# Sigmoid autoencoder on one core: the sixth tile's middle 2010 output columns move from GpSimd's DMA queue to ScalarE's

## The chip, the cores and the metric

The kernel runs on one core of one Trainium2 chip. The metric is the device time in microseconds (us) of one execution. The core's five engines each follow a stream of instructions of their own, and its 16 DMA engines carry every transfer between HBM and the on-chip memory, whichever engine issued it.

## The reference

`x` is 1024 x 10202, `w` is 10202 x 32, `b` has 32 entries, all float32. The output `y` has the shape of `x`:

```
h = sigmoid(x @ w + b)      # 1024 x 32
y = sigmoid(h @ w.T)        # 1024 x 10202
```

Reading `x` is 41.8 MB and writing `y` is 41.8 MB. The arithmetic is small beside the movement, but `x` comes with its rows on the partitions, and to sum over its columns TensorE must first turn every 128 x 128 block of it.

## The kernel before

The 1024 rows are 8 tiles (0 to 7) of 128 rows. The 10202 columns are 5 chunks (0 to 4) of 2048 columns, the last of which starts at column 8154 and so overlaps the one before it by 38 columns. `x_sb` and `y_sb` hold two tiles each, for even and odd tiles ("parity").

TensorE works chunk by chunk. In one chunk step it turns the 16 blocks of a chunk of tile t into PSUM (L403), adds the chunk before it into the sum for `h` (L410), and makes the logits of a chunk of an earlier tile (L428). VectorE copies the turned blocks out of PSUM (L332), and ScalarE turns logits into `y_sb` with two sigmoids of 128 x 1024 for each chunk (L277). The decoding of a tile runs one tile behind its encoding, so tile 5's `y` is made while tile 6 and the first chunk of tile 7 are turned.

Transfers of a tile are cut in two moves (L39 `MOVES = [0, 3]`): chunks 0 to 2 (6144 columns, 3072 KB) and the other 4058 columns (2029 KB). Three engines issue them:

- SyncE (L166 `load`) issues the loads of `x`: move k of tile t + 2 goes out as soon as move k of tile t has been turned. The last two, for tile 7, are issued at L168 like all the others.
- ScalarE (L245 `store`) issues the stores of `y` behind the first sigmoid of the next chunk. A tile's first move goes out once its chunk 2 is done, its second move once its chunk 4 is done. Tiles 0 and 6 store chunk 0 by itself (L250).
- GpSimd (L236 to L241) issues, for the tiles in `WIDE_TILES`, the 2010 columns 6144 to 8153 (`WIDE_COLS`). They are complete with chunk 3, so this store does not wait for chunk 4. ScalarE then stores only the last 2048 columns in the second move (L256, L257).

GpSimd's part for one tile is four transfers: a tiny one of `AHEAD[n]` rows from `x` into a scratch tensor (L237, issued ahead of the wait), the store of rows 0 to 125 (L239), another tiny one of `BETWEEN[n]` rows (L240), and the store of rows 126 and 127 (L241). The tiny ones have no use for the result.
Buffers are used again under these waits: the sigmoids of tile t wait for the stores of tile t - 2 that read the same columns (L264 to L269). For a tile behind one of `WIDE_TILES` these are ScalarE's second move and GpSimd's two stores. At the end SyncE waits for every store, and for GpSimd's tiny transfers (L194 to L202).

ScalarE's last stores are those of tile 6 (chunk 0; chunks 1 and 2; the second move) and of tile 7 (first move, second move). Tile 7's logits and sigmoids run alone at the end, alternating between two PSUM regions.

Of the kernel before, what the change touches and what calls it, by code (L numbers as in the profile page):

```python
# [5 lines left out]
def rec_autoencoder(nc: bass.Bass, x: bass.AP, w: bass.AP, b: bass.AP, y: bass.AP):  # L6
# [17 lines left out]
    P = 128  # L24
# [18 lines left out]

    WIDE_TILES = [3, 5]
    WIDE_ROWS = 126
    AHEAD = [5, 6]
    BETWEEN = [11, 10]
    WIDE_COLS = slice(MOVES[1] * CHUNK, V - CHUNK)  # L50
    HALF = (WIDE_COLS.stop - WIDE_COLS.start) // 2
    assert WIDE_COLS.start + 2 * HALF == WIDE_COLS.stop and WIDE_ROWS % 14 == 0  # L52
    assert all((AHEAD[n] + 14 + BETWEEN[n] + P - WIDE_ROWS) % 16 == 0 for n in range(2))  # L53
    assert all(t % 2 for t in WIDE_TILES)

    W_ORDER = [0, CHUNKS - 1, 1, 2, 3]
# [25 lines left out]
    with ctx:  # L82
# [6 lines left out]
        def sem(name):  # L89
            return ctx.enter_context(nc.semaphore(name))  # L90
# [44 lines left out]
        probs_ready = sem("probs_ready")  # L135
        wide_stored = [sem(f"wide_stored{n}") for n in range(len(WIDE_TILES))]
        rest_stored = [sem(f"rest_stored{n}") for n in range(len(WIDE_TILES))]
        moved_ahead = [sem(f"moved_ahead{n}") for n in range(len(WIDE_TILES))]
        moved_between = [sem(f"moved_between{n}") for n in range(len(WIDE_TILES))]

# [13 lines left out]
        def probs_done(t, c):  # L154

            return PROBS_FIRST + EVACS * (CHUNKS * t + c + 1)
# [8 lines left out]
        def _(sp):  # L165
# [30 lines left out]
            for each in stored:  # L196
                sp.wait_ge(each, 16 * TILES // 2)
            for n in range(len(WIDE_TILES)):
                sp.wait_ge(wide_stored[n], 16)
# [5 lines left out]
        def _(pool):  # L205
# [7 lines left out]
            def move_few(rows, col):  # L213

                return nc.gpsimd.dma_start(spare[0:rows, col:col + 8].rearrange("p (a b) -> p a b", b=4)[:, :, 0:2],  # L215
                                           x_tiles[0, 0:rows, 0:8].rearrange("p (a b) -> p a b", b=4)[:, :, 0:2])

            def store_rows(t, rows):
                return nc.gpsimd.dma_start(y_tiles[t, rows, WIDE_COLS], y_sb[rows, t % 2, WIDE_COLS],  # L219
                                           max_dma_last_dim=4 * HALF)  # L220
# [15 lines left out]
            for n, t in enumerate(WIDE_TILES):  # L236
                move_few(AHEAD[n], 16 * n).then_inc(moved_ahead[n], 16)  # L237
                pool.wait_ge(probs_ready, probs_done(t, CHUNKS - 2))
                store_rows(t, slice(0, WIDE_ROWS)).then_inc(wide_stored[n], 16)  # L239
                move_few(BETWEEN[n], 16 * n + 8).then_inc(moved_between[n], 16)  # L240
                store_rows(t, slice(WIDE_ROWS, P)).then_inc(rest_stored[n], 16)  # L241
# [262 lines left out]
```

## Time and profile before

| | us |
|---|---|
| median of 3 runs | 207.18 |
| lowest and highest of them | 206.86, 208.4 |
| the profiled execution, its own time | 207.49 |
| the profiled execution, span from first to last instruction | 205.7 |

The profiled execution's time is 1.8 us more than its span, which is what lies around the instructions, and 0.3 us more than the median. Times in the views are counted from the start of the span. The DMA share of a view is the mean over the 16 DMA engines; in short stretches a transfer's whole packet is booked where it starts, so shares over 1 stand beside shares that are too low. "Issue to landing" is the time from the issue of a transfer to the arrival of its last part.

### The profile page before, as it was taken

Reading aid. Unit: us, or ns where it says so; the run is one execution under the profiler, and the core shown is the slowest. Engines: PE = TensorE matmul, PEld = TensorE weight load, DVE = VectorE, ACT = ScalarE, POOL = GpSimd, SP = SyncE. Lnnn points to the kernel's source line nnn. Section 1 sums busy time; section 2 is a strip of 40 time slices with the busy share of each in tenths; the row PEclk is TensorE's granted clock in tenths of the full one; section 3 lists DMA queues with packets and bytes.
Section 4 is the critical chain, followed back from the end, with each engine's and each line's share of the span. In section 5 each row is a group of like instructions: output and inputs, shape, how many; then the busy total and the mean of one; then the engine's idle time right before and its main releaser. Section 6 shows DMA issues by size and latency. Waiting matters only on the chain.

```text
span 205.7 us, 5503 instructions
## 1 busy us (share of the span) xinstructions
PE 179.9 (87%) x2272; PEld 129.9 (63%) x2272; DVE 107.1 (52%) x177; ACT 80.9 (39%) x91; POOL 7.2 (3%) x20
## 2 busy tenths in 40 slices
PE   7884999999999999999999999799996999968200
PEld 6764877677776777767777767577766776712000
DVE  0796996446665556654566545466643564400000
ACT  3000003354533465334553445525333433469800
POOL 5000000000000000000001300000003000000000
PEclk9999999999999999999999999999997999988855
DMA  6999999999999999999999999999999999998896
GB/s 221 421 405 433 438 432 449 380 438 435 418 431 445 420 454 408 421 442 447 420 419 436 430 421 434 410 374 452 435 428 417 418 411 423 387 427 379 363 423 287
DMA packets 6688, 85.00 MB, mean 413 GB/s; under 512 B 920, under 2 KB 920, under 8 KB 1944
## 3 DMA queue, kind: packets, MB, share of 16 engines
q1 hardware_dynamic: 3568, 43.10, 49.8%
q10 hardware_dynamic: 2600, 39.73, 45.5%
q0 software_dynamic: 512, 2.06, 2.8%
q8 instruction: 5, 0.08, 0.2%
q14 instruction: 3, 0.02, 0.0%
HBM read 43.10 MB, written 41.79 MB: 413 GB/s over the span
## 4 chain that ended last, share of the span: by engine, by line
PE 59%; DMA 24%; ACT 5%; issue 3%; DVE 2%; SPq 1%; ACTq 0%; DVEq 0%
PE work_ps L403 29%; DMA x_sb<-in_r_x_dram 24%; PE logit_ps L428 14%; PE work_ps L410 13%; ACT y_sb L277 4%; PE work_ps L418 1%; DVE turned L332 1%; PE work_ps L428 1%; SPq L172 1%; DVE w_cols L342 1%; SPq L184 0%; SPq L183 0%; SPq L181 0%; ACT h_sb L290 0%; DVE quarters L338 0%
## 5 line engine op out<-in xcount | busy, mean ns | idle before, releaser
L332 DVE COPY turned<-work_ps 128x512 f32<-128x512 f32 x160 | 99.5, 683 | 69.2 <-PE work_ps L403 69.0
L403 PEld LDWEIGHTS work_ps<-ident,x_sb 128*128 128x128 f32 x640 | 79.6, 196 | 33.3 <-issue 28.1
L403 PE MATMUL work_ps<-ident,x_sb 128*128 128x128 f32 x640 | 90.6, 291 | 7.2 <-DMA x_sb<-in_r_x_dram 7.0
L277 ACT ACTIVATE y_sb<-logit_ps 128x1024 f32<-128x1024 f32 x74 | 71.7, 1022 | 63.7 <-PE logit_ps L428 63.7
L428 PE MATMUL logit_ps<-w_cols,h_sb 32*128 32x512 f32 x296 | 43.1, 652 | 1.9 <-ACT y_sb L277 1.9
L410 PE MATMUL work_ps<-turned,w_sb 128*32 128x128 f32 x1280 | 43.2, 276 | 0.0
L410 PEld LDWEIGHTS work_ps<-turned,w_sb 128*32 128x32 f32 x1280 | 32.5, 109 | 5.6 <-issue 1.1
L290 ACT ACTIVATE h_sb<-work_ps,bias 128x128 f32<-128x128 f32 x8 | 2.9, 368 | 47.2 <-PE work_ps L418 47.2
L428 PEld LDWEIGHTS logit_ps<-w_cols,h_sb 32*128 32x128 f32 x296 | 11.8, 186 | 11.1 <-issue 6.7
L219 POOL DMA_DIRECT2D out_dram<-y_sb x4 | 2.7, 671 | 149.7 <-ACT y_sb L277 149.7
L418 PEld LDWEIGHTS work_ps<-quarters,same_d 128*128 128x128 f32 x16 | 2.4, 188 | 6.0 <-DVE quarters L338 5.2
L277 ACT ACTIVATE y_sb<-work_ps 128x1024 f32<-128x1024 f32 x6 | 5.9, 1051 | 0.3 <-PE work_ps L428 0.3
L428 PE MATMUL work_ps<-w_cols,h_sb 32*128 32x512 f32 x24 | 4.2, 770 | 1.4 <-ACT y_sb L277 0.9
L342 DVE STREAM_TRANSPOSE w_cols<-w_sb 128x512 f32<-128x512 f32 x5 | 5.2, 1031 | 0.4 <-DMA w_sb<-in_L_rec_w_dram 0.4
L464 PE MATMUL work_ps<-ident 128*128 128x128 f32 x16 | 3.7, 424 | 1.5 <-POOL ident L223 1.5
L418 PE MATMUL work_ps<-quarters,same_d 128*128 128x128 f32 x16 | 3.9, 326 | 0.4 <-DVE quarters L338 0.4
L464 PEld LDWEIGHTS work_ps<-ident 128*128 128x128 f32 x16 | 3.3, 228 | 1.5 <-POOL ident L223 1.5
L338 DVE COPY quarters<-work_ps 128x128 f32<-128x128 f32 x8 | 2.3, 292 | 3.0 <-PE work_ps L410 2.4
L428 PEld LDWEIGHTS work_ps<-w_cols,h_sb 32*128 32x128 f32 x24 | 1.0, 184 | 3.9 <-ACT y_sb L277 3.2
L215 POOL DMA_DIRECT2D spare<-in_r_x_dram x4 | 2.4, 592 | 0.3 <-issue 0.3
L306 ACT ACT_TABLE_LOAD x1 | 1.3, 1283 | 2.7 <-issue 2.7
L229 POOL TENSOR_SCALAR_AFFINE_SELECT same_d<-same_d 128x128 f32<-128x128 f32 x4 | 1.2, 308 | 0.6
(14 smaller groups left out, 2.3 us busy)
## 6 DMA issues: line engine op xcount, KB each, us to landing
x_sb<-in_r_x_dram SPq DMA_DIRECT2D x6, 3072.0 KB, 26.6
out_dram<-y_sb ACTq DMA_DIRECT2D x6, 3072.0 KB, 23.1
x_sb<-in_r_x_dram SPq DMA_DIRECT2D x7, 2029.0 KB, 26.8
out_dram<-y_sb ACTq DMA_DIRECT2D x6, 2029.0 KB, 20.0
x_sb<-in_r_x_dram SPq DMA_DIRECT2D x5, 1024.0 KB, 9.8
out_dram<-y_sb ACTq DMA_DIRECT2D x4, 1024.0 KB, 13.4
out_dram<-y_sb ACTq DMA_DIRECT2D x2, 2048.0 KB, 12.0
x_sb<-in_r_x_dram SPq DMA_DIRECT2D x1, 2048.0 KB, 22.3
```

Of the source, the lines that this page charges most:

```text
L215: return nc.gpsimd.dma_start(spare[0:rows, col:col + 8].rearrange("p (a b) -> p a b", b=4)[:, :, 0:2], x_tiles[0, 0:rows, 0:8].rearrange(" ...
L219: return nc.gpsimd.dma_start(y_tiles[t, rows, WIDE_COLS], y_sb[rows, t % 2, WIDE_COLS], max_dma_last_dim=4 * HALF)
L277: nc.scalar.activation(cols[:, e * per:(e + 1) * per, :], logits[:, e * per * BANK:(e + 1) * per * BANK].rearrange("p (g v) -> p g v", v=B ...
L290: nc.scalar.activation(h_sb[:, parity, :], sum_ps[:, P:2 * P], ACT.Sigmoid, bias=bias[:, 0:1]).then_inc(h_ready, 1)
L332: nc.vector.tensor_copy(turned[:, slot, :], bank[:, :]).then_inc(round_copied, 1)
L338: nc.vector.tensor_copy(quarters[:, :], sum_ps[:, 0:P]).then_inc(quarters_copied, 1)
L342: nc.vector.transpose(w_cols[:, c, :].rearrange("k (i m) -> k m i", i=D), w_sb[:, c, :, :]).then_inc(w_cols_ready, 1)
L403: ins = nc.tensor.transpose(bank[:, j * P:(j + 1) * P], blocks[:, m, :], ident[:, :])
L410: ins = nc.tensor.matmul(sum_ps[j * D:(j + 1) * D, 0:P], w_sb[:, c, r % CHUNK_ROUNDS * ROUND + j, :], turned[:, (parity * ROUNDS + r) % TU ...
L418: nc.tensor.matmul(sum_ps[:, P:2 * P], same_d[:, :], quarters[:, :], start=True, stop=True).then_inc(sum_ready, 1)
L428: ins = nc.tensor.matmul(logits[:, g * BANK:(g + 1) * BANK], h_sb[at, parity, :], w_cols[at, c, :], start=True, stop=True)
L464: nc.tensor.transpose(turn_ps[0][:, 0:P], ident[:, :], ident[:, :])
```

## The change

Tile 5 (the sixth) leaves `WIDE_TILES`, and the lists that go with it lose their second entry:

```diff
-    WIDE_TILES = [3, 5]
+    WIDE_TILES = [3]
     WIDE_ROWS = 126
-    AHEAD = [5, 6]
-    BETWEEN = [11, 10]
+    AHEAD = [5]
+    BETWEEN = [11]
...
-    assert all((AHEAD[n] + 14 + BETWEEN[n] + P - WIDE_ROWS) % 16 == 0 for n in range(2))
+    assert all((AHEAD[n] + 14 + BETWEEN[n] + P - WIDE_ROWS) % 16 == 0 for n in range(len(WIDE_TILES)))
```

GpSimd stores the 2010 columns of tile 3 as before and does nothing for tile 5. ScalarE's second move of tile 5 grows from the last 2048 columns to all 4058. Four semaphores go, and with them two waits of ScalarE ahead of tile 7's chunk 3 and four of SyncE at the end.

## Rows read from the trace of the kernel before

**Rows 1.** The page: busy time of the engines.

```profile
PE 179.9 (87%) x2272; PEld 129.9 (63%) x2272; DVE 107.1 (52%) x177; ACT 80.9 (39%) x91; POOL 7.2 (3%) x20
```

**Rows 2.** The page: granted clock, DMA share and rate in 40 slices.

```profile
PEclk9999999999999999999999999999997999988855
DMA  6999999999999999999999999999999999998896
...
DMA packets 6688, 85.00 MB, mean 413 GB/s; under 512 B 920, under 2 KB 920, under 8 KB 1944
```

**Rows 3.** Chain of waits, from 120 us on: start, us, what.

```profile
121.30 34.75 DMA x_sb<-in_r_x_dram
...
185.40 0.36 ACT y_sb L277
...
191.82 2.91 ACT y_sb L277 x3
```

**Rows 4.** Timeline of PE, turning a chunk: start, us; in brackets idle before.

```profile
132.73 2.29 PE L403 MATMUL work_ps<-ident,x_sb 128*128 128x128 f32 x16 [1.08 <-DMA x_sb<-in_r_x_dram]
...
156.28 3.63 PE L403 MATMUL work_ps<-ident,x_sb 128*128 128x128 f32 x16 [1.97 <-DMA x_sb<-in_r_x_dram]
...
170.69 2.21 PE L403 MATMUL work_ps<-ident,x_sb 128*128 128x128 f32 x16
```

**Rows 5.** Timeline of ACT: the end of tiles 5 and 7.

```profile
166.68 0.34 ACTq L259 DMA_DIRECT2D out_dram<-y_sb  x1
...
190.92 1.06 ACT L277 ACTIVATE y_sb<-logit_ps 128x1024 f32<-128x1024 f32 x1
191.09 0.34 ACTq L259 DMA_DIRECT2D out_dram<-y_sb  x1
...
194.76 0.34 ACTq L259 DMA_DIRECT2D out_dram<-y_sb  x1
```

**Rows 6.** DMA issues at 185.42 and 194.76 us: KB each, us to landing.

```profile
out_dram<-y_sb ACTq DMA_DIRECT2D x1, 2029.0 KB, 7.4
...
out_dram<-y_sb ACTq DMA_DIRECT2D x1, 2029.0 KB, 10.2
```

**Rows 7.** Stretches: span, length, busy time of PE, PEld, DVE, ACT, POOL, clock, DMA share, GB/s.

```profile
144.00:156.00 12.00, 10.31 (x152) 6.99 (x140) 5.77 (x10) 5.42 (x6) 0.00 (x0) 1.00 1.01 433
160.00:172.00 12.00, 12.00 (x165) 8.66 (x158) 6.52 (x11) 5.31 (x7) 0.00 (x0) 1.00 1.03 420
...
184.00:192.00 8.00, 6.38 (x40) 1.46 (x32) 0.00 (x0) 7.72 (x10) 0.00 (x0) 0.81 0.85 358
...
185.60:186.20 0.60, 0.60 (x7) 0.08 (x4) 0.00 (x0) 0.60 (x1) 0.00 (x0) 0.50 0.20 82
...
191.60:191.90 0.30, 0.30 (x8) 0.00 (x0) 0.00 (x0) 0.30 (x2) 0.00 (x0) 1.00 0.13 54
```

**Rows 8.** Timeline of GpSimd: its transfers for tile 5.

```profile
114.39 0.56 POOL L215 DMA_DIRECT2D spare<-in_r_x_dram  x1
156.70 0.78 POOL L219 DMA_DIRECT2D out_dram<-y_sb  x1 [41.74 <-ACT y_sb L277]
...
158.03 0.57 POOL L219 DMA_DIRECT2D out_dram<-y_sb  x1
```

**Rows 9.** DMA issues at 129.7, 156.70 and 166.68 us: KB each, us to landing.

```profile
x_sb<-in_r_x_dram SPq DMA_DIRECT2D x1, 2029.0 KB, 37.8
...
out_dram<-y_sb POOLq DMA_DIRECT2D x1, 989.3 KB, 16.4
...
out_dram<-y_sb ACTq DMA_DIRECT2D x1, 1024.0 KB, 13.8
```

**Rows 10.** The page: DMA queues of ScalarE (q10) and GpSimd (q0).

```profile
q10 hardware_dynamic: 2600, 39.73, 45.5%
q0 software_dynamic: 512, 2.06, 2.8%
```

**Rows 11.** SyncE's waits on L201: ns min/median/max, first and last start.

```profile
L201 SPq EVENT_SEMAPHORE  x2: 28/28/28, 140.0 to 205.2; - x2
```

## The prediction, made before the changed kernel ran

> **What bounds the kernel now.** I read the page first. PE is busy for 87% of the span, and no other compute engine comes near it [rows 1]. The DMA row is at 9 in all but three slices, at 413 GB/s over the span [rows 2]. So two things compete: TensorE's order of work, and 85 MB through 16 DMA engines that are hardly ever all idle. The chain of waits says how they take turns: through the middle TensorE runs on its own, then it waits for one load of x (issued at 121.30, landed 34.75 us later), and from there it is TensorE and ScalarE to the last sigmoid at 191.82 + 2.91 = 194.7 us [rows 3]. The chain stops there, but the span goes on to 205.7. ScalarE issues tile 7's two stores at 191.09 and 194.76 [rows 5], and the second one takes 10.2 us to land [rows 6]: 194.76 + 10.2 = 205.0. What is left is SyncE's waits.
>
> That last stretch is pure transfer. The two stores are 3072 + 2029 KB = 5.22 MB. ScalarE's queue moves 39.73 MB in 45.5% of 16 engines' span [rows 10], which is 39.73 / (0.455 x 205.7 x 16) = 26.5 GB/s for an engine, 424 for all, so 5.22 MB take 12.3 us. Counted back from 205.0 this begins at 192.7. The store before them, issued at 185.42, landed 7.4 us later, at 192.8 [rows 6]. So the last DMA engine goes without a pause from tile 6 into tile 7. The others don't: the share is 0.85 over 184 to 192, 0.20 at 185.6 to 186.2 (3 of 16 engines, 82 GB/s), and 0.13 at 191.6 to 191.9 (2 of 16) [rows 7]. Most engines have caught up with the stores and wait for ScalarE's next issue; two or three lag. The end is therefore set by two nearly equal things: the issue at 191.09, which is TensorE's and ScalarE's pace, and the one or two DMA engines that are latest. This is the bound the change can touch.
>
> **The change, part by part.**
>
> Up to 156.70 us the kernels differ in one tiny transfer of 6 rows, issued at 114.39 [rows 8]. TensorE's wait of 1.97 us and its slow chunk at 156.28 [rows 4] lie before the store that goes. I count nothing for it; what it could be worth is a rival below.
>
> GpSimd's issues for tile 5 (0.78, 0.57 and the tiny ones) go. Nobody waits for GpSimd, so 0.
>
> ScalarE's instructions: the store at 166.68 stays one instruction at its place behind the same wait, and the larger stores cost its queue the same 0.34 us [rows 5]: 0. Two waits ahead of tile 7's chunk 3 go. SyncE's like waits take 28 ns [rows 11], so 0.06 us at most; ScalarE waits for logits there, so I take 0.
>
> The bytes are the same, but the 1.03 MB change queue. GpSimd's queue moved 2.06 MB in 2.8% of 16 engines' span [rows 10]: 92 engine-us, 22.4 GB/s for an engine against 26.5. Tile 5's half costs 46.1 engine-us there and 38.8 on ScalarE's: 7.3 engine-us, or 0.46 us for each of the 16. Its cover: most engines idle for part of 184 to 192, 15% of 8 us or 1.2 us in the mean [rows 7], so for them the 0.46 us only lengthen an idle time. Bounds for a mean engine: 0 to -0.46.
>
> The Trainium skill says, in "DMA: Bandwidth & Descriptors", section "Issuing engines are not separate DMA queues", that transfers from ScalarE, SyncE and GpSimd all run on the same 16 engines, and that spreading them saves only issue time. By that rule the queue is worth 0 either way. The trace agrees roughly: 433 GB/s with two queues at 144 to 156, 420 with three at 160 to 172 [rows 7].
>
> The 1.03 MB also become available later: 166.68 in place of 156.70. Does an engine run dry in between? The share at 160 to 172 is 1.03 [rows 7]. ScalarE's 1024 KB issued at 166.68 took 13.8 us to land [rows 9], though 1.05 MB alone need 2.5. So 11.3 us of work stood ahead of or beside it; without GpSimd's 2.4 us there are still about 9. Nothing runs dry: 0. The larger store will land at about the old 180.5, and tile 7's chunk 3 writes its columns at 190.92 [rows 5]: 10 us to spare. SyncE's last load (129.7 + 37.8 = 167.5 [rows 9]) gets a larger share and lands earlier; TensorE turns those columns from 170.69 [rows 4], so it was not late: 0.
>
> What decides is which engine is latest. The store of 126 rows was written for 14 engines with 9 rows each; two get none. A row of it is 8040 bytes. On ScalarE's queue all 16 get 8 rows. So each of the 14 loses one row (0.3 us) and the dearer queue on eight (0.4 us): about -0.7 us. Each of the two left out gains 8 rows, 64.3 KB / 26.5 GB/s = +2.4 us. If the latest engine is one of the 14, it comes 0.7 us earlier. That is worth less at the end, as the others' own end is close: free engines start on tile 7 no earlier than 191.9 [rows 7], and 191.9 + 12.3 = 204.2, which with a landing time behind the last packet is 204.2 to 205.0. Bounds: -0.7 to 0. If the two left out now sit at least 3 us ahead, nothing comes of them; if less, they take over. I can't read their place from these rows, so I take -0.2, near the no-change end, since what replaces the latest engine is at most 0.7 earlier and may be one of the two.
>
> SyncE's end: four waits fewer behind the last landing, 4 x 28 ns [rows 11] = -0.1 us.
>
> Sum: -0.2 - 0.1 = -0.3 us. The profiled execution had a span of 205.7 and a time of 207.49, so 205.4 and 207.2; the median is 0.3 below that execution: **206.9 us**.
>
> **Rivals.**
>
> *A. The sheltered engines become the latest (slower).* The place: the two DMA engines that had no row of the 126-row store, from 166 us on. The price: +2.4 us each, less their lead. The point from which it decides: a lead under 2.4 us on today's latest engine. For it: at 185.6 to 186.2 three engines were behind the rest [rows 7], so leads are small in general, and with a lead of 1.2 us the end is 1.2 us later, 208.4; with none, 209.6. Against: two of 16 were just spared 2.4 us, so by 180 they should be among the early ones; that uses up exactly the price, and leaves them in the crowd, not behind it. The Trainium skill states the mechanism in "DMA: Bandwidth & Descriptors", section "Why a DMA increments its semaphore by 16 and not by 1": GpSimd's transfers on fewer than 16 engines go to consecutive ones from a round-robin cursor. It adds an exception in which 126 rows would fall on all 16; then this rival would be worth nothing and the forecast stays.
>
> *B. TensorE's wait for tile 7's load shrinks (faster).* The wait of 1.97 us at 156.28 was followed by a chunk of 3.63 us at a granted clock of 1.2 GHz for part of it, against 2.21; the wait of 1.08 us at 132.73 was followed by one of 2.29 [rows 4]. If the tiny transfer of 6 rows had held that load by 0.9 us, TensorE gains 0.9 + 1.4 = 2.3 us, and the stores can use the 1.2 us of idle in 184 to 192: 205.9. Against: it is a few bytes in a queue that is served between large packets.
>
> *C. The early start mattered.* If the queues run dry before 166.68, up to the whole 2.4 us of transfer is lost: 209.6. The 13.8 us speak against it.
>
> **How the numbers follow.** Chances: forecast 0.68, A 0.22, B 0.07, C 0.03. The likeliest is 206.9. A's price is spread over 0 to 2.4, centre 208.4; B gives 205.9. Three runs of the same kernel lie 206.86 to 208.4 apart, which the range has to hold as well: 206.1 to 208.5, with B's low end and the upper part of A and C left out. A measurement of this kernel tells about 1% (2.1 us) from no change. Slower by more needs the top of A or C: 0.07. Faster by more needs more than B: 0.03. Within 1%: 0.90.
>
> **What would show it.** Right: GpSimd's queue at about half its share; TensorE's timeline to 191 us the same within 0.3; the store at 166.68 landing near 180 to 181; a DMA share in 184 to 192 no higher than 0.85; tile 7's last store landing within 0.3 us of 10.2 after its issue. Wrong by A: one or two engines busy where the rest idle at 185.6 to 186.2 and 191.6 to 191.9, and last landings of tile 6's second move later than 192.8 and of tile 7's later than 205.0, with the same issue times. Wrong by B: the wait and the slow chunk at 156 gone. Wrong by C: a DMA share well under 1 between 160 and 172.

## The result, and the profile after

The changed kernel takes 207.88 us (median of 21 runs, 207.24 to 208.88), the kernel before on the same chips 206.96 (21 runs, 206.35 to 208.57). The ratio is 1.004, with a 95% interval of 1.0024 to 1.0056: slower by 0.9 us where 0.3 us less was forecast. It is rival A's direction. The profiled execution has a span of 206.5 us and a time of 208.37.

The page of the changed kernel: its DMA share in 40 slices, and the three queues (packets, MB, share of 16 engines):

```profile
PEclk9997899999999999999999999999999999999655
DMA  6999999999999999999999999999999999999991
...
q1 hardware_dynamic: 3568, 43.10, 49.6%
q10 hardware_dynamic: 2600, 40.76, 46.4%
q0 software_dynamic: 256, 1.03, 1.3%
```

The two slices of 8 near the end of [rows 2] are gone, and there is a 1 at the very end. GpSimd's queue has half its bytes. The timelines of the changed kernel show that TensorE was early, not late. PE, at the load it waited for in [rows 4], and ScalarE's last two stores:

```profile
154.74 2.30 PE L403 MATMUL work_ps<-ident,x_sb 128*128 128x128 f32 x16 [0.46 <-DMA x_sb<-in_r_x_dram]
```

```profile
187.77 0.34 ACTq L259 DMA_DIRECT2D out_dram<-y_sb  x1
...
191.44 0.34 ACTq L259 DMA_DIRECT2D out_dram<-y_sb  x1
```

The wait is 0.46 us instead of 1.97, the chunk behind it took 2.30 instead of 3.63 at full clock, and the last two stores went out 3.3 us earlier than in [rows 5]. The end is still 0.8 us later. The DMA issues of the changed kernel at 163.81 (tile 5's whole second move) and 191.44, KB and us to landing:

```profile
out_dram<-y_sb ACTq DMA_DIRECT2D x1, 2029.0 KB, 17.2
...
out_dram<-y_sb ACTq DMA_DIRECT2D x1, 2029.0 KB, 14.4
```

Tile 5's move lands at 181.0, as forecast. The last store takes 14.4 us instead of 10.2 [rows 6] and lands at 205.8. Stretches of the changed kernel (columns as in [rows 7]) say who carries it:

```profile
184.00:192.00 8.00, 3.42 (x24) 0.94 (x24) 0.00 (x0) 7.41 (x9) 0.00 (x0) 1.00 1.02 431
...
200.00:202.00 2.00, 0.00 (x0) 0.00 (x0) 0.00 (x0) 0.00 (x0) 0.00 (x0) 0.50 0.60 252
202.00:203.50 1.50, 0.00 (x0) 0.00 (x0) 0.00 (x0) 0.00 (x0) 0.00 (x0) 0.50 0.13 54
203.50:204.50 1.00, 0.00 (x0) 0.00 (x0) 0.00 (x0) 0.00 (x0) 0.00 (x0) 0.50 0.08 32
204.50:205.50 1.00, 0.00 (x0) 0.00 (x0) 0.00 (x0) 0.00 (x0) 0.00 (x0) 0.50 0.04 16
```

The share no longer dips before 192. Then it falls away while the last store is under way: 0.13 is 2 of 16 engines, 0.08 and 0.04 are about one (1/16 is 0.06). Most of the others are finished some 3 us ahead of the last landing. The same stretches of the kernel before, just ahead of its last store's issue at 194.76 and at the end, are another picture:

```profile
194.00:194.50 0.50, 0.00 (x0) 0.00 (x0) 0.00 (x0) 0.50 (x1) 0.00 (x0) 0.50 0.11 49
...
202.00:203.00 1.00, 0.00 (x0) 0.00 (x0) 0.00 (x0) 0.00 (x0) 0.00 (x0) 0.50 1.02 438
203.00:204.00 1.00, 0.00 (x0) 0.00 (x0) 0.00 (x0) 0.00 (x0) 0.00 (x0) 0.50 0.83 357
204.00:204.50 0.50, 0.00 (x0) 0.00 (x0) 0.00 (x0) 0.00 (x0) 0.00 (x0) 0.50 0.02 0
```

There nearly all engines waited for the last issue, and then they finished together. In the changed kernel the last store went out 3.3 us earlier and one DMA engine, as it seems, sets the time. That reading is what the experiments test. No view names the engines, so they are found by leaving them out.

### The profile page after: what moved, and what is told of

Read it like the earlier page. It is cut to its first block, busy times and chain, and to the rows that moved or that the text cites. A ratio compares the mean times of both kernels' runs of the same rounds, so it can differ in the third digit from the quotient of the medians.

```text
span 206.5 us, 5496 instructions
## 1 busy us (share of the span) xinstructions
PE 178.0 (86%) x2272; PEld 129.5 (63%) x2272; DVE 107.3 (52%) x177; ACT 80.8 (39%) x91; POOL 4.7 (2%) x16
## 3 DMA queue, kind: packets, MB, share of 16 engines
q0 software_dynamic: 256, 1.03, 1.3%
## 4 chain that ended last, share of the span: by engine, by line
PE 60%; DMA 22%; ACT 5%; issue 2%; SPq 2%; DVE 1%; DVEq 0%; ACTq 0%
PE work_ps L403 30%; DMA x_sb<-in_r_x_dram 22%; PE logit_ps L428 14%; PE work_ps L410 14%; ACT y_sb L277 5%; PE work_ps L418 1%; DVE turned L332 1%; SPq L172 1%; SPq L183 0%; DVE w_cols L342 0%; SPq L184 0%; SPq L181 0%; ACT h_sb L290 0%; DVE quarters L338 0%; DVE bias L366 0%
## 5 line engine op out<-in xcount | busy, mean ns | idle before, releaser
L428 PE MATMUL logit_ps<-w_cols,h_sb 32*128 32x512 f32 x296 | 42.2, 640 | 2.4 <-ACT y_sb L277 2.4
L428 PE MATMUL work_ps<-w_cols,h_sb 32*128 32x512 f32 x24 | 3.4, 638 | 1.9 <-ACT y_sb L277 1.4
L219 POOL DMA_DIRECT2D out_dram<-y_sb x2 | 1.3, 669 | 109.1 <-ACT y_sb L277 109.1
L215 POOL DMA_DIRECT2D spare<-in_r_x_dram x2 | 1.2, 623 | 0.3 <-issue 0.3
```

What stands on the lines that cost most here:

```text
L428: ins = nc.tensor.matmul(logits[:, g * BANK:(g + 1) * BANK], h_sb[at, parity, :], w_cols[at, c, :], start=True, stop=True)
```

## The experiments

Each ratio is to the kernel before, timed in the same rounds, with its 95% interval. "Places" are the program's count: place 0 is where its first tiny transfer begins, so `AHEAD` of 5 leaves out places 3 and 4 and `AHEAD` of 6 places 4 and 5. The diffs are against the kernel before unless said otherwise. Theory A and theory C are the prediction's rivals A and C. The notes below call the slowest DMA engine the slow engine.

**All sixteen engines, early.** Tile 5's store as one of 128 rows, without its tiny transfers (the waits for what no longer exists go too, and are left out here):

```diff
...
+                if n == 1:
+                    pool.wait_ge(probs_ready, probs_done(t, CHUNKS - 2))
+                    store_rows(t, slice(0, P)).then_inc(wide_stored[n], 16)
+                    continue
                 move_few(AHEAD[n], 16 * n).then_inc(moved_ahead[n], 16)
...
```

> Tile 5's 2010 columns stay on GpSimd's queue and start early, but in one store of 128 rows, 8 on each of the 16 DMA engines, so no engine is left out. Theory A (the engines left out become the latest): as slow as the changed kernel or a little slower, ratio to before 1.004 to 1.006, about 207.9 us. Theory C (the early start mattered): as fast as before, ratio 0.999 to 1.001.

Measured: 1.007 (1.0044 to 1.0096), 208.2 us. The early start and GpSimd's queue are kept, and the loss is there all the same. It is not smaller than the change's, and a little above theory A's range. Theory C falls, and so does every explanation by the queue or by the start.

**126 rows, late.**

```diff
-                pool.wait_ge(probs_ready, probs_done(t, CHUNKS - 2))
+                pool.wait_ge(probs_ready, probs_done(t, CHUNKS - 2 + n))
```

> Tile 5's 126-row store stays on GpSimd's queue with its two engines left out, but waits for chunk 4, so it starts when ScalarE's second move does. Theory A: as fast as before, ratio 0.999 to 1.001. Theory C: as slow as the changed kernel, ratio 1.003 to 1.006.

Measured: 1.0025 (0.9999 to 1.0052), between the two theories. So it ran again beside the changed kernel on one chip:

> The changed kernel, on the same chip as the next run: ratio 1.002 to 1.006, to compare the late store with.

> Tile 5's 126-row store on GpSimd's queue, late. The first time this gave 1.0025 with an interval from no change to half a per cent. Theory A alone: ratio 0.998 to 1.002, clear of the changed kernel's. A part of the loss from the later start: 1.001 to 1.004. The later start alone: the same as the changed kernel.

Measured: the changed kernel 1.005 (1.0032 to 1.0068), the late store 1.0013 (0.9989 to 1.0038). Leaving the two engines out gives back most of the loss without the early start. A remainder of 0.1 to 0.2% for the start is possible and not shown, as both intervals of the late store reach down to no change.

**No store on GpSimd's queue.**

```diff
-    WIDE_TILES = [3, 5]
+    WIDE_TILES = []
```

> No tile's columns on GpSimd's queue: ScalarE stores both tiles 3 and 5 whole. Theory A: the engine that is latest in the changed kernel gets 8 more rows of 8040 bytes, 2.4 us, and nothing hides it there: ratio to before 1.013 to 1.017, about 210.2 us. Theory C: at tile 3 an early start can be worth no more than at tile 5, so twice the change's loss, ratio 1.007 to 1.009, about 208.8 us.

Measured: 1.0126 (1.0103 to 1.0148), 209.34 us. Taking tile 3's shelter away as well costs 0.86% more, 1.8 us, twice what tile 5's cost. That is just under theory A's range (1.013 to 1.017), which counted the 2.4 us in full, and well above theory C's (1.007 to 1.009). The end of its profile, stretches:

```profile
200.80:202.80 2.00, 0.00 (x0) 0.00 (x0) 0.00 (x0) 0.00 (x0) 0.00 (x0) 0.50 0.19 81
202.80:204.30 1.50, 0.00 (x0) 0.00 (x0) 0.00 (x0) 0.00 (x0) 0.00 (x0) 0.50 0.05 22
204.30:205.30 1.00, 0.00 (x0) 0.00 (x0) 0.00 (x0) 0.00 (x0) 0.00 (x0) 0.50 0.08 32
205.30:206.30 1.00, 0.00 (x0) 0.00 (x0) 0.00 (x0) 0.00 (x0) 0.00 (x0) 0.50 0.04 16
```

Now the crowd is done by 202.8 and one engine works alone for more than 3 us. This kernel has no transfer by GpSimd at all, so the slow engine is not made slow by GpSimd's queue.

**Which two are left out.** Only the tiny transfers' rows change, nothing in the order of the work:

```diff
-    AHEAD = [5, 6]
-    BETWEEN = [11, 10]
+    AHEAD = [5, 14]
+    BETWEEN = [11, 2]
```

> As before, but the tiny transfer ahead of tile 5's store has 14 rows in place of 6 and the one between 2 in place of 10, so by the program's count the store leaves out places 12 and 13 in place of 4 and 5. Theory A: the slow engine gets 9 rows of the store, one more than in the changed kernel: ratio to before 1.005 to 1.008, about 208.3 us. Theory C, or one in which it doesn't matter which two are left out: ratio 0.999 to 1.001.

Measured: 1.0071 (1.0051 to 1.0091), 208.57 us. The same bytes in the same queues at the same moments are 1.6 us slower when the wrong two engines are spared. Two more narrow it down, `[5, 5]` with `[11, 11]`, and `[5, 7]` with `[11, 9]`:

> As before, but tile 5's store leaves out places 3 and 4 by the program's count, as tile 3's does. Theory A with the slow engine at place 4: as before, ratio 0.998 to 1.002. With the slow engine at place 5: as in the run that left out 12 and 13, ratio 1.005 to 1.008.

> As before, but tile 5's store leaves out places 5 and 6. Theory A with the slow engine at place 4: as in the run that left out 12 and 13, ratio 1.005 to 1.008. With the slow engine at place 5: ratio 0.998 to 1.002.

Measured: places 3 and 4 left out, 1.0012 (0.998 to 1.0045), 207.31 us; places 5 and 6, 1.0054 (1.0027 to 1.008), 208.52 us. The two intervals overlap, but the two kernels were timed in the same rounds, and against each other their means differ by 1.0 us (95% interval 0.6 to 1.5). With the run before, the picture has one reading: as fast as before whenever place 4 is spared at tile 5, slower whenever it isn't. The slow engine is at place 4. Stretches at the end of the kernel that leaves out 3 and 4:

```profile
198.80:200.80 2.00, 0.00 (x0) 0.00 (x0) 0.00 (x0) 0.00 (x0) 0.00 (x0) 0.50 1.01 430
200.80:202.30 1.50, 0.00 (x0) 0.00 (x0) 0.00 (x0) 0.00 (x0) 0.00 (x0) 0.50 0.87 368
202.30:203.30 1.00, 0.00 (x0) 0.00 (x0) 0.00 (x0) 0.00 (x0) 0.00 (x0) 0.50 0.23 97
203.30:204.30 1.00, 0.00 (x0) 0.00 (x0) 0.00 (x0) 0.00 (x0) 0.00 (x0) 0.50 0.04 16
```

The crowd is busy to 202.3 and the lone stretch is under 1 us. Where places 5 and 6 are left out, the last stretch is that of about two engines and not of one:

```profile
204.00:205.00 1.00, 0.00 (x0) 0.00 (x0) 0.00 (x0) 0.00 (x0) 0.00 (x0) 0.50 0.15 65
```

In the profile of the kernel that leaves out 3 and 4, too, ScalarE's last store went out early:

```profile
191.88 0.34 ACTq L259 DMA_DIRECT2D out_dram<-y_sb  x1
```

The tiny transfer that the change removes is in this kernel, and the store still goes out 2.9 us ahead of [rows 5]. So TensorE's better pace in the changed kernel's profile needs no help from the change; one profile each can't say more.

**The packets themselves.** The trace keeps start, length, queue and size of every DMA packet, though not its engine. In the kernel with no store on GpSimd's queue, never fewer than 16 packets are in flight from 50 to 150 us. 2137 packets of SyncE's and ScalarE's queues that start there have 24576, 16384 or 16232 bytes, and their usual times are 912, 611 and 606 ns. 68 of them take 20 to 200 ns longer, 3.4 us in all, and no two of these overlap by more than 13 ns. So they sit on one engine, which falls behind by at least 3.4 us in 100 while it works beside the others. In its lone stretch its seven packets of 16232 bytes take 609 to 624 ns, so alone it is hardly slower than usual: it doesn't lose the time there, it only shows there what it has lost.

The packets can also be joined to engines, since one starts within 6 ns of the end of the one before it, and every engine gets 8 rows of each large load and of each store by ScalarE. This is a reconstruction, not a view. By it the engine with the long packets has no row of tile 3's store wherever GpSimd issues it as 126 rows, and no row of tile 5's in the kernel before, in the late store and where places 3 and 4 are left out. It has 8 rows of the 128-row store and 9 where 5 and 6 or 12 and 13 are left out. It is the last engine in the changed kernel, in the one with the 128-row store, where 12 and 13 are left out and in the one with no store by GpSimd. Where 5 and 6 are left out, another engine ends 0.1 us behind it, and in both profiles of the late store another is last by 1 us or more. The late store's remainder need not be the slow engine's, then.

**Only tile 5.**

```diff
-    WIDE_TILES = [3, 5]
-    AHEAD = [5, 6]
-    BETWEEN = [11, 10]
+    WIDE_TILES = [5]
+    AHEAD = [6]
+    BETWEEN = [10]
```

> GpSimd stores the 2010 columns of tile 5 and not those of tile 3; places 4 and 5 are left out. Theory A (what counts is how many rows the slow engine is spared in all, wherever): as the changed kernel, ratio 1.003 to 1.006. If only the relief near the end counts, because the loads of x wait for the slow engine at other places: ratio 0.999 to 1.001.

Measured: 1.0023 (0.9996 to 1.005). Inconclusive: it excludes neither. Its profile, which is of the longest of its 12 executions, leans to theory A, as about one engine is at work from 203 us on:

```profile
203.00:204.00 1.00, 0.00 (x0) 0.00 (x0) 0.00 (x0) 0.00 (x0) 0.00 (x0) 0.50 0.09 33
204.00:205.00 1.00, 0.00 (x0) 0.00 (x0) 0.00 (x0) 0.00 (x0) 0.00 (x0) 0.50 0.04 16
```

**Three tiles.** `WIDE_TILES = [1, 3, 5]`, `AHEAD = [5, 5, 6]`, `BETWEEN = [11, 11, 10]`, and a larger scratch tensor:

> Tile 1's 2010 columns go by GpSimd too, with places 3 and 4 left out: 24 rows fewer on the slow engine than with none. Theory A: in the kernel before the slow engine is no longer the latest, so another 2.4 us buys nothing, ratio 0.998 to 1.002. If the slow engine were still the latest there: ratio 0.990 to 0.995.

Measured: 1.0069 (1.0041 to 1.0097), 208.73 us. A miss for both: a third store doesn't buy nothing, it costs 1.4 us. PE's timeline at tile 6's first chunk in this kernel, and its queues:

```profile
136.87 3.67 PE L403 MATMUL work_ps<-ident,x_sb 128*128 128x128 f32 x16 [5.35 <-DMA x_sb<-in_r_x_dram]
```

```profile
q1 hardware_dynamic: 3568, 43.10, 49.2%
q10 hardware_dynamic: 2600, 38.70, 44.1%
q0 software_dynamic: 768, 3.09, 4.3%
```

TensorE waited 5.35 us for a load and then ran a slow chunk. This profile is of the longest of the 12 executions (210.17), so the wait may be more than the usual one. The queues' shares, times the span of 208.3, are 97.6% or 203.3 us of work for each engine. The same sum is 201.8 in the kernel before [rows 2, 10] with q1's 49.8%, 200.9 in the changed one and 200.3 with no store on GpSimd's queue (49.3% and 47.3% of 207.3). The bytes are equal, so every sheltering store costs the mean engine time: 0.6, then 0.9, then 1.5 us as stores are added. Each sum is good to 0.3 us, and profiles of one form agree: the five other profiles with two such stores of 126 rows give 201.5 to 201.6. GpSimd's queue as such is not what costs. With tile 5's store on it as 128 rows over all engines, the sum is 97.0% of 207.2, or 201.0, which is 0.1 more than in the changed kernel. A shelter is paid for by everybody.

**One engine left out.** Both tiles as 120 rows over 15 engines, then 8 rows on 8 others:

```diff
-    WIDE_ROWS = 126
-    AHEAD = [5, 6]
-    BETWEEN = [11, 10]
+    WIDE_ROWS = 120
+    AHEAD = [5, 7]
+    BETWEEN = [2, 2]
```

> Both tiles' 2010 columns by GpSimd as before, but as 120 rows over 15 DMA engines, 8 on each, with only place 4 left out, and 8 more rows one each on 8 other engines. Theory A with one slow engine: the second engine that was left out needs no shelter, so as fast as before, and up to 0.3 us faster, as 7 engines carry a row less: ratio 0.998 to 1.000. If both neighbours need shelter (one of them at place 3 or 5): ratio 1.004 to 1.007.

Measured: 1.009 (1.0068 to 1.0113), 209.12 us. A clear miss, outside both expectations. Its queues and the end of its profile:

```profile
q1 hardware_dynamic: 3568, 43.10, 49.4%
q10 hardware_dynamic: 2600, 39.73, 45.7%
q0 software_dynamic: 480, 2.06, 3.0%
```

```profile
200.80:202.80 2.00, 0.00 (x0) 0.00 (x0) 0.00 (x0) 0.00 (x0) 0.00 (x0) 0.50 0.97 414
202.80:204.30 1.50, 0.00 (x0) 0.00 (x0) 0.00 (x0) 0.00 (x0) 0.00 (x0) 0.50 0.66 281
```

This is another picture than the lone engine: two thirds of the engines are still busy at 202.8 to 204.3. The sum of the shares is 98.1% of 207.3, or 203.4 us for each engine, 1.6 more than before for the same bytes. So this form of the store is dearer for all, in GpSimd's queue (3.0% against 2.8) and beside it. Why 15 engines should be dearer than 14 is open, and the time of this run doesn't answer whether the engine beside place 4 needs shelter. The packets, joined as above, show no second engine with a run of long ones, and the slow engine is here 1.9 us ahead of the last.

**One big store in place of two.** Against the changed kernel:

```diff
-    WIDE_COLS = slice(MOVES[1] * CHUNK, V - CHUNK)
+    WIDE_COLS = slice(MOVES[1] * CHUNK, V - 130)
...
-                pool.wait_ge(probs_ready, probs_done(t, CHUNKS - 2))
+                pool.wait_ge(probs_ready, probs_done(t, CHUNKS - 1))
```

> The changed kernel, but tile 3's store by GpSimd is widened from 2010 to 3928 columns (rows of 15712 bytes) and starts once chunk 4 is done; ScalarE stores the last 130 columns. One store then spares the slow engine 4.7 us, as much as both of the kernel before. If the total that it is spared counts, and GpSimd's queue costs by the store: ratio 0.997 to 1.000. If that queue costs by the byte or the packet: ratio 0.999 to 1.002. If relief is needed near the end: as the changed kernel, 1.004.

Measured: 0.9982 (0.9953 to 1.0012), 206.9 us against 207.16. The loss of the change is made good with tile 5 still on ScalarE's queue. What counts is the sum that the slow engine is spared, here 8 rows of 15712 bytes at tile 3. Its q0 row, and the last landing:

```profile
q0 software_dynamic: 416, 2.01, 2.4%
```

```profile
out_dram<-y_sb ACTq DMA_DIRECT2D x1, 2029.0 KB, 10.5
```

2.01 MB cost 2.4% here against 2.8% for 2.06 MB in two stores [rows 10], and the last store lands as quickly as in [rows 6]. It is the best version tried, but not shown to be faster than the kernel before.

## Why the prediction was wrong

- *The end of the kernel: the last store's issue and the latest engine are nearly equal.* Right for the kernel before: at 194.0 to 194.5 the share is 0.11, so all but about two engines wait for that issue. Its weakness was to stop there: the row of 0.20 at 185.6 to 186.2 shows that some engine is late, not which.
- *GpSimd's issues, ScalarE's instructions and waits, the 1.03 MB available later, SyncE's load: 0.* Borne out within what can be seen. Tile 5's store lands at 181.0, the share before 192 stays at 1.02, nothing ran dry. The late store's remainder of 0.1 to 0.2% leaves room for a small price of the start.
- *The dearer queue, -0.46 us for a mean engine.* Right sign, too small: 201.8 to 200.9 us, -0.9 +- 0.4. The step named the wrong owner, too: with the 128-row store on GpSimd's queue the sum is 201.0, so some 0.1 us belongs to the queue and the rest to the store over 14 engines. And a mean engine is not the latest; the saving only made the others finish earlier.
- *The latest engine, -0.2 us.* This is the step that failed. I argued that the two engines left out had been spared 2.4 us and so "should be among the early ones", and priced the step as if the latest engine stayed one of the 14. By the joined packets it is one of the 14 in the kernel before, but the slow engine ends only 0.3 us ahead of it. One of the two left out needs the shelter: it falls behind while the others run, and the stores that spare it had brought it back level with the crowd. Without them it is the lone engine of the last 2 us. With the bounds of that step, +2.4 less a lead, the measured +0.9 us would mean a lead of some 1.5 us (an estimate), part of it the wait for the last issue, or, with the queue's saving on its own packets counted, a little less.
- *Rival A (0.22).* It named place, engines and direction, though only one of its two engines is slow; its centre of 208.4 was 0.4 us too high against the 208.0 that a ratio of 1.004 makes of the 207.18. It deserved to be the forecast. Two signs for it stood in the code that I described and did not weigh: the tiny transfers do nothing but choose engines, and the two choices overlap in one place. A rotation that always spares the same engine is a statement about that engine, which the trace had no row against.
- *Rival B (0.07).* Its event took place in the profiled execution: the wait fell from 1.97 to 0.46 us and the slow chunk was gone. It bought nothing, and it came as well in a kernel that has the tiny transfer. *Rival C (0.03)* fell with the first experiment.

The rule of the Trainium skill in "DMA: Bandwidth & Descriptors", section "Why a DMA increments its semaphore by 16 and not by 1", that GpSimd's transfers on fewer than 16 engines go to consecutive ones from a moving cursor, agrees with these runs: moving the cursor by a few rows moved the time between 1.0012 and 1.0071. The exception it gives, in which 126 rows fall on all 16 engines, does not hold here, or the choice of places would not have mattered.

## What to carry to other kernels

When the DMA engines are the bound, look at the last microseconds engine by engine: a share of 0.06 means that 15 of 16 are done, and a faster compute engine or a cheaper queue then buys nothing. A transfer over fewer engines than 16 may be a shelter for a slow one; before such a transfer is replaced by an even one, ask whom it spares, and test it by sparing two others. Shelter by the largest single transfer that will do, and no more than needed: each further one over 14 engines cost the mean engine 0.6 to 1.5 us here.

## What the runs showed of the hardware

- One of the 16 DMA engines is slower than the rest while they run beside it: its packets take at least 3.4 us longer in 100 us, but in the lone stretch they take 609 to 624 ns where 606 is usual. Spared 16 rows of 8040 bytes (4.8 us at 26.5 GB/s) it keeps level, spared 8 it costs the kernel 0.9 us, spared none 2.6 us, with a lone stretch of over 3 us at the end. It was the same place, 4 by the program's count, in the runs that moved the places. The Trainium skill says in "DMA: Bandwidth & Descriptors", section "Latency and other measured facts", that engines 7 and 15 are usually the slower ones, with GpSimd's descriptor rings as its best guess of the cause. No view here gives the engine's number, but the guess does not fit this one: the long packets are there, and the lone stretch is longest, in the kernel in which GpSimd issues no transfer. Why it is slower is open.
- A store over 14 engines and a rest costs more than an even one: with the same bytes, the work of a mean engine rose from 200.3 us with no such store to 200.9, 201.8 and 203.3 with one, two and three. An even store of 128 rows by GpSimd, beside one such store, left it at 201.0.
- An earlier issue of the last store buys little here. It was at 191.88 us in the profiled execution of the kernel that leaves out places 3 and 4 (207.06 us), at 191.44 in the changed kernel's (208.37) and at 194.76 in that of the kernel before (207.49).
